# A delta-rule scan whose two waits per chunk stand without zero products

### What does this kernel compute?

```python
def step(S, xs):
    qi, ki, ui, wi = xs
    attn = jnp.where(fmask, 0.0, qi @ jnp.swapaxes(ki, -1, -2))
    u2 = ui - wi @ S
    oi = qi @ S + attn @ u2
    return (S + jnp.swapaxes(ki, -1, -2) @ u2, oi)
```

### What was edited?

Four zero products per chunk are taken out, 64 in all: the one ahead of the wait for `u2` and the three ahead of the wait for the new state. The waits and all real products stay as they are and in their order. All other zero products of the kernel stay.

```diff
@@ -523,7 +523,6 @@
         FILL_START = 10
         FILL_SOLVE, FILL_MIX, FILL_KEYS = (6, 9, 9, 3, 2), (3, 17, 18, 8, 3, 3, 2), 9
-        FILL_FIRST, FILL_STATE = 1, 3
@@ -1376,12 +1375,8 @@
                         own_scores(t, c)
                     elif t >= 1:
                         own_outputs(t - 1, c - 2)
-                    for _ in range(FILL_FIRST):
-                        mm(banks[:, 4, P:L], zeros_b[:, 0:P], zeros_b[:, P:L], start=False, stop=False)
                     pe.wait_ge(*due("u2_ready", i + 1))
                     mm(su, kt_all[r, t, :], u2[r, t % 2, :], start=False, stop=False).then_inc(sig["su_ready"], 1)
-                    for _ in range(FILL_STATE):
-                        mm(banks[:, 0, P:L], zeros_b[:, 0:P], zeros_b[:, P:L])
                 for y in range(2):
                     own_outputs(NT - 1, y)
```

### What does the profiler show before the change?

One profiled execution on the slowest core, in us unless ns is written; L12 is line 12 of the kernel. 1 busy time (PEld: TensorE's weight loads), 2 busy tenths in 40 slices (PEclk: granted clock), 3 DMA queues, 4 the chain that ended last, 5 costly groups with the idle time before them and its releaser, 6 DMA issues.

```text
span 942.4 us, 10489 instructions; the slowest of 8 cores (933.5 to 942.4 us)
## 1 busy us (share of the span) xinstructions
PE 873.0 (93%) x4075; PEld 454.2 (48%) x4075; DVE 448.0 (48%) x883; ACT 325.9 (35%) x497; POOL 100.8 (11%) x119
## 2 busy tenths in 40 slices
PE   7987999997999989999999989899999998789998
PEld 3576844443444333565344433476444444553443
DVE  1165522224588253664387535364342327834322
ACT  1353210131446531455246640454502236434121
POOL 0074500003100000100010000110100033100000
PEclk7989955589899999999999999999999999999999
DMA  7930000000000000000000000200000000000000
GB/s 183 269 135 1 2 0 1 1 0 1 0 1 1 1 1 0 1 2 1 1 1 0 1 0 1 89 2 1 1 1 0 1 1 1 1 1 1 1 0 11
DMA packets 10406, 16.83 MB, mean 18 GB/s; under 512 B 3890, under 2 KB 6964, under 8 KB 9844
## 3 DMA queue, kind: packets, MB, share of 16 engines
q1 hardware_dynamic: 10356, 16.16, 5.9%
HBM read 15.89 MB, written 0.26 MB: 17 GB/s over the span
## 4 chain that ended last, share of the span: by engine, by line
PE 62%; DVE 13%; issue 5%; ACT 5%; POOL 2%; POOLq 0%; ACTq 0%; PEldq 0%; DVEq 0%
PE banks L645 58%; DVE work L1622 5%; ACT L2045 2%; ACT work L2045 1%; ACT sq L2045 1%; PE banks L792 1%; POOL work L2438 1%; PE banks L752 1%; POOL km L2489 1%; PE banks L798 0%; POOLq L608 0%; DVE hT L1500 0%; PE banks L680 0%; PE banks L921 0%; DVE delta L1990 0%
## 5 line engine op out<-in xcount | busy, mean ns | idle before, releaser
L2045 ACT ACTIVATE work<-banks 128x512 f32<-128x512 f32 (+8 forms) x266 | 175.5, 679 | 287.0 <-PE banks L645 276.1
L645 PE MATMUL banks<-work,weights 128*128 128x512 f32 (+3 forms) x440 | 207.1, 596 | 3.3 <-DVE work L1824 2.5
L645 PE MATMUL banks<-zeros_b 128*128 128x512 bf16 (+2 forms) x543 | 142.1, 377 | 3.0 <-DVEq L2013 1.8
L645 PE MATMUL banks<-delta 128*128 128x128 f32 (+7 forms) x700 | 121.4, 346 | 11.8 <-DVE delta L1924 8.2
L1622 DVE TENSOR_REDUCE work<-banks 128x1 f32<-128x512 f32 (+3 forms) x192 | 113.3, 620 | 28.6 <-PE banks L645 27.5
L645 PEld LDWEIGHTS banks<-work,weights 128*128 128x128 f32 (+2 forms) x440 | 78.6, 188 | 96.6 <-issue 82.9
L645 PEld LDWEIGHTS banks<-delta 128*128 128x128 f32 (+2 forms) x700 | 90.0, 211 | 49.7 <-issue 32.9
L645 PE MATMUL banks<-km,qs 128*128 128x512 f32 (+5 forms) x224 | 94.4, 447 | 7.8 <-DVE work L1622 2.6
L1890 DVE TENSOR_TENSOR work<-work,banks 128x512 f32<-128x512 f32 x64 | 44.0, 688 | 100.5 <-ACT work L2045 76.9
L645 PEld LDWEIGHTS banks<-zeros_b 128*128 128x128 bf16 x543 | 52.3, 106 | 74.7 <-issue 47.7
L645 PE MATMUL banks<-hT,weights 128*128 128x512 f32 x156 | 81.3, 630 | 6.7 <-POOLq L608 3.9
(11 more groups left out here) (259 smaller groups left out, 766.2 us busy)
## 6 DMA issues: line engine op xcount, KB each, us to landing
weights<-in_mo_gate SPq DMA_DIRECT2D x1, 2048.0 KB
weights<-in_mo_up SPq DMA_DIRECT2D x1, 2048.0 KB
weights<-in_mo_down SPq DMA_DIRECT2D x1, 2048.0 KB, 7.7
weights<-in_ff_w SPq DMA_DIRECT2D x1, 1024.0 KB
delta<-in_de_taps SPq DMA_DIRECT2D x1, 768.0 KB, 6.5
delta<-in_levels SPq DMA_DIRECT2D x1, 320.0 KB, 5.5
delta<-in_band_qk SPq DMA_DIRECT2D x1, 320.0 KB
delta<-in_band_kq SPq DMA_DIRECT2D x1, 320.0 KB
```

Source lines behind the costliest of these rows:

```text
L645: return pe.matmul(o, lhsT, rhs, start=start, stop=stop, skip_group_check=True)
L2045: return act.activation(o, i, fn, **k)
```

### How long did it take before?

| what | value |
|---|---|
| median of three runs | 947.21 us |
| lowest, highest of the three | 945.3, 1010.23 us |
| the profiled execution | 944.19 us |
| its slowest core's span | 942.4 us (cores 933.5 to 942.4) |
| mean granted TensorE clock, by core | 0.933 to 0.941 |
| TensorE busy with products | 873.0 us, 93% of the span |
| VectorE busy | 448.0 us, 48% |
| ScalarE busy | 325.9 us, 35% |
| all zero products | 543, 142.1 us busy, mean 377 ns |
| zero products of 384 columns between 121 and 184 us | 64, 26.3 us busy, mean 512 ns |

### What happened to the run time?

Change in run time: -2.6%.

| | before | after |
|---|---|---|
| median of four executions, us | 946.25 | 921.59 |
| ratio, 95% interval | | 0.9738 [0.9706, 0.977] |
| profiled execution, us | 944.19 | 921.02 |
| spans of the eight cores, mean, us | 936.9 | 914.8 |
| mean granted clock, by core | 0.933 to 0.941 | 0.944 to 0.952 |

The ratio leaves out the one slow execution of each kernel (1010.23 us of before, 935.78 us of after).

The account below looks back on a forecast made before the run. TensorE's in-order queue was taken to set the pace of the serial scan. 0.43 us plus 0.55 to 0.6 made about 1.0 us per chunk, about 15.7 us over sixteen; 947.2 - 15.7 = 931.5 us, range 925 to 940.

Parts of the forecast that it names:

- TensorE's queue sets the pace and that the chain can close up: Scan: in-order TensorE shows no idle time; without the fills about 1.0 us of each 3.94 us chunk comes back.
- The three fills ahead of the state cost 0.55 to 0.6 us per chunk: Scan, wait for the new state: state ready at 150.29, next weights loaded at 150.97; 0.55 to 0.6 us comes back.
- The wake of TensorE after the state: Scan, after VectorE writes the state: without fills TensorE has to be woken, estimated at about 0.1 us.
- The one fill ahead of u2 costs 0.43 us per chunk: Scan, wait for u2: TensorE does outputs until 148.74, the zero product pushes the state product to 149.17, costing 0.43 us.
- The clock in the scan is not bought by these fills: Scan: clock was 0.50 with the fills and no row shows it lower, so real products don't get slower.
- The clock might rise a microsecond or two later in the mix, or stay at half through it: Behind the scan: rise delayed a microsecond or two, or half clock through the mix, ending at 950 us; slower chance 0.03.

### Why the prediction had the right side and the wrong size

The forecast was 931.5 us with a range of 925 to 940, faster but within 2%; over 2% had a chance of 0.2. The kernel took 921.6, a ratio of 0.9738 [0.9706, 0.977].

In each of the sixteen chunks TensorE multiplies the state by w, VectorE writes u2, TensorE forms the state product from u2, and VectorE writes the new state. Between its two products TensorE has side work: in a tile of four chunks, scores in the first two and outputs of the tile before in the last two. A step is the time from one u2 to the next.

**The main cause.** The zero products stood in TensorE's queue ahead of products that the serial chain waits for, and in chunks with scores the one ahead of u2 also kept the state product from running beside the scores. Without them the sixteen chunks take 39.26 us from the first u2 to the last instead of 58.72, and the end of the scan is 1.50 us shorter: 20.96 of the 22.2 us that the mean core won. With the three ahead of the state put back alone, that span was 48.31 us; with the one ahead of u2 put back alone, it was 49.42.

**That TensorE's queue sets the pace and that the chain can close up: right.** In a chunk with outputs the step fell by 1.05 us, from 3.93 to 2.88, where about 1.0 had been worked out.

**The three fills ahead of the state cost 0.55 to 0.6 us per chunk: right.** Put back alone they cost 0.57 to 0.62 in every kind of chunk. The wake of TensorE after the state, estimated at 0.1, took 0.06.

**The one fill ahead of u2 costs 0.43 us per chunk: wrong, and this is the term that was mis-sized.** It was read from one chunk, with outputs, and multiplied by sixteen. There it is right (0.43). In the chunks with scores it costs 0.74 and 1.10 us. A score product uses 32 of the array's 128 rows, and so does the state product behind it; with nothing between them they run side by side: their six passes (an fp32 product shows as two records) kept the engine busy for 0.8 us where it had been 1.6. The zero product uses all rows, and with it between them they run one after the other. A zero product of 32 columns in place of 384, which takes 0.29 us less, still cost 0.80 us in the second chunk with scores and 0.14 in a chunk with outputs. With no zero product and the heads of the scores swapped, the short step moved to the other chunk (2.73 and 2.37 us became 2.37 and 2.74), so it goes with the heads, and with them their rows. Not shown apart are the rows from the PSUM banks: the heads bring both, and the zero product writes the bank of the state product. Over the fifteen steps this one product costs 49.42 - 39.26 = 10.2 us, where 15 x 0.43 makes 6.5. That is 3.7 of the 5.3 us by which the scan and its end gave more than the 15.7 forecast. Most of the rest is the three others (9.1 us over the steps, where 15 x 0.55 makes 8.3) and the end of the scan (1.50 us, where a sixteenth chunk at 0.98 was counted).

The rows that could have shown it were there: in the kernel before, the six passes of 32 rows of such a chunk took 1.6 us at a mean of 497 ns. The state product alone took 0.79 of them, so the two score products shared the other 0.8 and ran side by side already.

The Trainium skill, TensorEngine Tiling (Array Packing), section Key Properties, says that tiles of the array work in parallel and that a change of tiling mode drains the engine. The trace agrees with the first by the 1.6 us that became 0.8. The steps with the zero product of 32 columns fit the second, but no run here tells a drain for the change of mode from a wait for busy rows. The 2.73 - 2.37 = 0.36 us between the two chunks with scores arise with no zero product between the products, where the state product shares its rows with a score product.

**The clock in the scan is not bought by these fills: right.** It was 0.50, 1.2 GHz, with TensorE 62.02 us busy of 63 before and 35.82 of 42 after (core 0).

**The clock might rise a microsecond or two later in the mix, or stay at half through it: not as an effect of the change.** On core 0, five microseconds behind the scan had a clock of 0.54 before and 0.73 after, and the mix that follows took 35.6 us on average over the cores instead of 37.0. But with the heads swapped and no zero products it took 37.4, and on the slowest core after the clock was still 0.50 from 160 to 164 us, though 1.00 from 166 to 168.

**What stays open.** The scan accounts for 21.0 us. Put into the forecast in place of 15.7 they give 926.2 us, which is inside the range and still 4.6 above the measured 921.6. The ratio stands for 24.8 us with an interval from 946 x 0.023 = 21.8 to 946 x 0.0294 = 27.8. The kernel with swapped scores has the same scan (39.27 us) and came to 0.9766 [0.973, 0.9801], some 22 us. The mean of the eight cores was 935.7 to 938.2 us in four executions of the kernel before and 913.0 to 916.3 in three of the kernel after, also some 22 us apart. The rest is thus no firm effect of the fills. Part of it is which core is slowest: in the profiled executions the slowest before reached the scan at 121.2 us against a mean of 116.4, and the slowest after at 117.6 against 115.2, in code that did not change. Another part is the mix, which takes 35 or 38 us. Five of eight cores had the long one before, one of eight after, six of eight with swapped scores and no zero products; with the one ahead of u2 put back it was four, with the three put back one, with the one of 32 columns none. It goes with the clock behind the scan. Over the five microseconds that begin 2.5 us after the last u2, the clock was 0.50 on 18 of these 48 cores; 17 of them have the long mix, and no other core has. Why it rises later on one core than on another stays open.

### What carries over to other kernels?

Filler work ahead of a wait is free only if it ends before the wait does, so price it from the gap between the moment its wait is fulfilled and the moment the next real instruction starts, once for each kind of iteration and not from one of them. Here, filler on TensorE's full array also separated products of 32 rows that otherwise run side by side, so ask what stands on each side of it. And look at the granted clock before keeping filler for the clock's sake: here it stood at half speed with and without.

### What did the runs show of the hardware?

- Three fp32 products of 32 rows each, two scores and the state product, overlapped almost wholly: six passes of 497 ns in 0.8 us. A single zero product of 32 columns on 128 rows between them added 0.80 us to the step from one chunk to the next (2.37 to 3.17 us).
- The clock stayed at 0.50, 1.2 GHz, over the 63 us that hold the scan on core 0, although the records show TensorE busy for 62.02 of them. The Trainium skill, TensorE: Matmul & The Clock Gate, Part 1, says that the clock gate is set by how busy the engine has been of late. By the busy time in the records this does not come out here, 62.02 of 63 us at the low clock, so that busy time does not foretell the clock.
- The mix lost 3.1 us on a core where the clock rose late behind the scan and fell again under small products. Windows of the slowest core after (core 1), and a last one of core 0 of the same execution:

```profile
177.00:179.00 2.00, 1.98 (x13) 1.18 (x12) 0.00 (x0) 0.69 (x1) 0.00 (x0) 0.99 0.03 8
179.00:181.00 2.00, 2.00 (x11) 2.00 (x11) 0.00 (x0) 0.00 (x0) 0.00 (x0) 0.50 0.00 0
181.00:183.00 2.00, 2.00 (x10) 1.62 (x10) 0.39 (x3) 0.01 (x1) 0.00 (x0) 0.50 0.00 0
...
171.00:173.00 2.00, 1.98 (x19) 1.94 (x18) 0.00 (x0) 0.01 (x1) 0.00 (x0) 1.00 0.04 8
```

The sixteen products of 12 columns and the eight of 4 that fall here took from 178.04 to 182.36, or 4.32 us. On core 0 the clock was still 1.00 from 171 to 173 and they took from 171.06 to 173.76, or 2.70. There the clock fell under zero products instead (0.50 from 175 to 177). The difference is 1.6 of the 3.1 us by which the mix took longer on core 1 (38.1 against 35.0); another 1.3 were lost ahead of these products, from the mix's first subtraction to its first zero product (8.2 us against 6.9).
